# The second expert's row list behind the first transposes, the search's second round ahead of the first up product, and the unread products moved

### What is the reference?

```python
xf = x.reshape(n_tok, h)                       # 4096 x 256
Sm = softmax(xf @ Wr + br, axis=-1)            # 4096 x 8
G_t, idx_t = top_k(Sm.T, n_tok // E)           # 512 tokens of each expert
tokens = xf[idx]                               # gather of rows
mid = silu(einsum('keh,ehf->kef', tokens, Wu) + bu)       # up product
out = einsum('kef,efh->keh', mid, W_down) + b_down        # down product
y = zeros_like(xf).at[idx].add(G[..., None] * out)        # scatter-add
x = layernorm(x + y)
```

### What does the change do?

The second list moves behind the transposes of expert 0, and its one-hot is made in four pieces that are waited for one by one. The search's first round and the count of its second go ahead of it, and the guess of its third round too; the second round's count was behind the second up block. Of the five unread products behind the first list four remain, the one behind the first count is dropped, and the transposes now have one before each of the second, third and fourth tile (512, 256 and 512 columns) instead of one before the third alone. The second list's wait now counts four pieces, and later lists' waits are shifted to match.

```diff
 def lists(e):                                   # TensorE
-    if e:
-        pe.wait_ge(s_hot, e + FIRSTS)
+    if e > 1:
+        pe.wait_ge(s_hot, e - 1 + 2 * FIRSTS)
     for s in range(NT):
-        if e == 0 and s % (NT // FIRSTS) == 0:
-            pe.wait_ge(s_hot, s // (NT // FIRSTS) + 1)
+        if e < 2 and s % (NT // FIRSTS) == 0:
+            pe.wait_ge(s_hot, FIRSTS * e + s // (NT // FIRSTS) + 1)
 ...
 def turn(e):                                    # TensorE
     for k in range(KT):
         if e == 0:
-            if k == KT // 2:
-                warm(1, BLK // 2)
+            if k:
+                warm(1, BLK // 2 if k == KT // 2 else BLK)
             pe.wait_ge(s_first[k], 16)
 ...
 def expert(e):                                  # TensorE
-        if e == 0 and f == 1:
-            count_second(1)
 ...
 lists(0)
-warm(5, BLK)
+warm(4, BLK)
+count_second(0)
+turn(0)
+count_second(1)
 lists(1)
-turn(0)
-count_second(0)
-warm(1, BLK // 2)
 ...
 def spread(e):                                  # VectorE
-    pieces = 1 if e else FIRSTS
+    pieces = 1 if e > 1 else FIRSTS
 ...
 def expert(e):                                  # VectorE
             for r in range(2 + 4 * e, 4 + 4 * e):
-                guess(r)
+                if r > 2:
+                    guess(r)
                 settle(r)
 ...
 dve.wait_ge(s_sv2, 1)
+guess(0)
+settle(0)
+guess(1)
 spread(1)
-guess(0)
+settle(1)
+gates(0)
 numbers(1)
-settle(0)
-gates(0)
-guess(1)
+guess(2)
 spread(2)
-settle(1)
```

### Where does the old version spend its time?

One profiled execution on the slowest core, in us unless ns is written; L12 is line 12 of the kernel. 1 busy time (PEld: TensorE's weight loads), 2 busy tenths in 40 slices (PEclk: granted clock), 3 DMA queues, 4 the chain that ended last, 5 costly groups with the idle time before them and its releaser, 6 DMA issues.

```text
span 413.9 us, 5760 instructions
## 1 busy us (share of the span) xinstructions
PE 354.0 (86%) x1699; PEld 243.4 (59%) x1699; DVE 236.3 (57%) x867; ACT 149.5 (36%) x358; POOL 171.5 (41%) x259
## 2 busy tenths in 40 slices
PE   8999999999998992115989999999999999999800
PEld 6878886666776661002636758485767667474600
DVE  0776567576788998887856475623040404946140
ACT  2333332345676895431023041312213040956000
POOL 0040025001458897000531363607445367577772
PEclk9999999999999997555969999999999999999965
DMA  8864634600033555990120273606544369966220
GB/s 253 266 224 145 209 116 141 225 17 2 26 105 128 170 183 185 35 127 16 37 68 2 56 133 108 118 6 146 128 102 59 90 98 354 346 194 214 91 86 36
DMA packets 50400, 52.17 MB, mean 126 GB/s; under 512 B 12305, under 2 KB 43202, under 8 KB 50370
## 3 DMA queue, kind: packets, MB, share of 16 engines
q1 hardware_dynamic: 44418, 40.67, 34.5%
q0 software_dynamic: 5952, 11.15, 12.3%
HBM read 33.84 MB, written 17.96 MB: 125 GB/s over the span
## 4 chain that ended last, share of the span: by engine, by line
PE 56%; POOL 14%; DVE 14%; issue 7%; DMA 5%; ACT 1%; POOLq 0%; DVEq 0%; SPq 0%; ACTq 0%
PE ps L831 11%; PE ps L868 11%; PE ps L634 7%; PE ps L658 6%; PE ps L650 5%; PE ps L803 3%; PE ps L731 3%; POOL heads L1589 2%; DVE qexp L1107 2%; POOL rstd L1515 2%; DMA heads<-ysum,idx 2%; PE ps L744 2%; DMA ysum<-yb,idx 2%; DVE heads L1297 2%; PE ps L874 2%
## 5 line engine op out<-in xcount | busy, mean ns | idle before, releaser
L1557 POOL DMA_INDIRECT xg<-table,idx x32 | 32.3, 1008 | 82.1 <-DVE idx L1234 47.6
L1446 ACT ACTIVATE ht_all<-ps,bup_s 128x512 f32<-128x512 f32 x40 | 27.4, 684 | 90.0 <-PE ps L831 90.0
L1564 POOL DMA_INDIRECT ysum<-yb,idx x20 | 34.3, 1715 | 29.2 <-DVE yb L1266 24.6
L831 PE MATMUL ps<-xgt,wup_s 128*128 128x512 f32 x80 | 37.8, 629 | 0.1
L868 PE MATMUL ps<-ht_all 128*128 128x256 f32 x160 | 36.3, 382 | 0.0
L868 PE MATMUL ps<-wdn_s,ht_all 128*128 128x256 f32 x160 | 36.2, 381 | 0.0
L831 PE MATMUL ps<-xgt,ht_all 128*128 128x512 f32 x80 | 35.9, 600 | 0.0
L634 PE MATMUL ps<-wqkv_s,heads 128*128 128x264 f32 x128 | 33.7, 412 | 0.7 <-DMA heads<-xt 0.7
L744 PE MATMUL ps<-wp_s,turned 128*128 128x264 f32 x128 | 33.7, 385 | 0.0
L868 PEld LDWEIGHTS ps<-ht_all 128*128 128x128 f32 x160 | 29.8, 190 | 5.1 <-issue 1.4
L868 PEld LDWEIGHTS ps<-wdn_s,ht_all 128*128 128x128 f32 x160 | 29.8, 190 | 4.4 <-issue 0.7
(11 more groups left out here) (205 smaller groups left out, 667.8 us busy)
## 6 DMA issues: line engine op xcount, KB each, us to landing
h_all<-x SPq DMA_DIRECT2D x8, 512.0 KB, 5.3
ht_all<-xtq SPq DMA_DIRECT2D x8, 512.0 KB, 3.7
table<-x SPq DMA_DIRECT2D x32, 128.0 KB, 1.7
ysum<-x SPq DMA_DIRECT2D x32, 128.0 KB, 1.8
h_all<-ysum SPq DMA_DIRECT2D x8, 512.0 KB, 8.9
out<-h_all SPq DMA_DIRECT2D x8, 512.0 KB, 4.1
heads<-xt SPq DMA_DIRECT2D x7, 512.0 KB, 3.9
wdn_s<-wdn SPq DMA_DIRECT2D x4, 640.0 KB
```

The costliest lines, as they stand in the source:

```text
L831: mm = pe.matmul(ps[:, f % 2, :], wups[e // GS % 2][:, c, f * P:(f + 1) * P], xgt[:, c, :], start=(c == 0), stop=(c == C - 1))
L1446: act.activation(mid[:, f, :], ps[:, f % 2, :], ACT.Silu, bias=bup_s[:, e // GS, f:f + 1]).then_inc(s_mid, 1)
L1557: pool.indirect_dma_start(out=xg[:, e % 2, j, :], out_offset=None, in_=table[:, :], in_offset=bass.IndirectOffsetOnAxis(ap=idx[:, e, j:j + ...
L1564: pool.indirect_dma_start(out=ysum[:, :], out_offset=bass.IndirectOffsetOnAxis(ap=idx[:, e, j:j + 1], axis=0), in_=yb[:, j, :], in_offset= ...
```

### What were the times without the change?

| what | value |
|---|---|
| median of 3 runs | 415.73 us |
| the three runs | 416.31, 414.55, 415.73 us |
| the profiled execution's own time | 415.69 us |
| its span | 413.9 us |
| mean granted TensorE clock | 0.929 of full |
| TensorE matmul busy | 354.0 us (86% of the span) |
| VectorE busy | 236.3 us (57%) |
| GpSimd busy | 171.5 us (41%) |

### What was expected?

TensorE was taken to bound the kernel around the change, and ahead of it the arrival of the first expert's rows. Terms of 0.7 and 2.26 us gave 2.96, taken as 2.7 us off: 413.0 us, range 411.9 to 416.0.

### What happened to the run time?

Run time went down by 0.5%.

The changed kernel takes 413.72 us, the median of 20 executions, where the kernel before took 415.45 us in 20 executions beside it. The ratio is 0.995 with a 95% interval of 0.9929 to 0.9971: about half a per cent faster. The ratio and its interval leave out executions more than 1.5% above the fastest of their kernel, four of the changed kernel's twenty among them (415.65 to 417.26 us), while the two medians are those of all twenty and have a ratio of 0.9958. The profiled execution gained more than the median: it took 412.99 us, where the one before took 415.69 us, and its span is 411.2 us after 413.9 us.

A forecast was written before the change was run, and what follows sets the result against it.

The forecast's parts named there:

- The main cause: First up products of expert 0: the clock stays at 2.4 GHz, so the first eight matmuls lose 2.26 us.
- The rows land earlier: Second row gather, 2.17 us, shrinks toward 0.95; the last rows land about 1.2 us earlier, near 207.6 us.
- The start of the up products: Behind the moved second list, which ends near 210.1 us: the up products start only 0.7 us earlier.
- the path of the forecast: Second list waits for its comparison, which follows two search rounds and ends near 209.4 us; list ends near 210.1 us.
- The sum of 2.96 us: Up to expert 0's first up products: 0.7 us from the earlier start plus 2.26 us from the clock.
- The second expert's gather: Gather of the second expert's rows: starts some 4 us later, with room until its transposes at 225 us.
- the clock stays: First up products: filled waits keep 2.4 GHz, the expected case, forecast 413.0 us; 0.54 for faster.
- the clock falls: During the moved list, 417.2 us, or as the up products begin, about 415.2 us; 0.08 slower, 0.38 same.
- The other side: Moved second list: runs at 1.2 GHz, up products start 1.5 us later, giving 417.2 us; 0.08 for slower.
- the milder case: Start of the up products: clock falls only there, about 415.2 us, no change; 0.38 for the same.

### Why was the prediction nearly right, and where it fell short?

**The main cause: the clock stayed at 2.4 GHz over the first up products.** The prediction took 2.26 us for this, from eight up matmuls of 5.80 us, most of it at 1.2 GHz, and eight of 3.54 us in the trace before. In the first trace of the change the sixteen took 6.97 us instead of 9.34 us, 2.37 us less, at a granted clock of 1.00 throughout, where it had been 0.50 from shortly after 208 us to shortly after 215 us. That the cause is the unread products between the transposes, and not the order, is shown by taking the two added ones out: with the order of the change, but only 256 columns between the transposes as before it, the clock fell just after 207.5 us, the sixteen matmuls took 9.11 us, and the kernel took 415.04 us, a ratio of 0.9999 (0.9975 to 1.0023) to the kernel before. Its twelve executions all had a mean granted clock of 0.925 or less, where 20 of 32 of the changed kernel had 0.930 or more. Filling the waits alone, in the old order, gave 0.9972 (0.9944 to 0.9999), and all its twelve executions had 0.927 or more.

In the traces, one of each kernel, the two parts add up. The second expert's transposes started 0.87 us earlier with the order alone, 2.37 us with the filling alone and 2.91 us with both; counted from the end of the first list it is 0.87, 2.47 and 3.17 us. In the times this is not settled: the intervals of the filling alone and of both together (0.995 and, in a second set of executions, 0.9956) overlap.

The Trainium skill, page "TensorE: Matmul & The Clock Gate", section "What's actually happening", says that the array is throttled by default and that activity releases it, at one of only two rates. The traces agree with the two rates: windows in which the clock did not change stand at 0.50 or 1.00. In a later trace of the changed kernel, though, the clock fell in a window in which TensorE was recorded as busy throughout (1.00 us of 1.00 us, clock 0.85), so a busy record alone did not go with a released clock.

**The rows land earlier.** The prediction saw the second gather's issue shrink from 2.17 us to about 0.95 once the second list's comparison was no longer beside it. It took 0.96 us, and the fourth rows were there by 207.86 us instead of 208.85 us. On the other side of the change, the comparison that moved to 213.38 us (2.29 us) has a gather of 3.05 us beside it. Both stretched gathers end 0.8 us behind the end of their comparison (204.51 after 203.67 us, 216.48 after 215.67 us). The Trainium skill, page "SBUF — State Buffer", section "SBUF: two separate sides", describes such a stall: VectorE and GpSimd share a pair of ports that one instruction holds until it ends, and a VectorE instruction with two inputs in SBUF blocks a GpSimd instruction there that reads SBUF. The trace fits this, as the comparison has two tensors as inputs and the gather takes its row numbers from one; the port itself no row shows.

**The start of the up products: the size was right, the path only in part.** 0.7 us was forecast, because the moved list would wait for its comparison. The up products started 0.52 us earlier in the trace, at 210.27 us. Counted from the end of the first list it is 0.78 us (10.76 us before, 9.98 us after); the first list itself ended 0.26 us later in this execution, since the clock had risen later ahead of it. But the list hardly waited. It began at 208.23 us, right behind the last transposes and 1.3 us before its comparison ended (209.55 us), no gap of TensorE shows in it, and its 2.04 us lie within the 1.84 to 2.09 us of other lists in the traces of this kernel. The transposes with their unread products and the list's own time set the start nearly alone. That the size held is luck in part: these ended the list 0.72 us behind the comparison, where the path of the forecast would have ended it too (0.7 us behind).

**The lead carries on.** The sum of 2.96 us stood as 2.91 us at the transposes of the second expert and still as 2.91 us when the fifth expert's down products ended; the span fell by 2.7 us, as forecast. The second expert's gather started 3.6 us later (210.94 after 207.31 us), and no wait for its rows followed, as forecast too.

**The step that fell short: one state of the clock for all executions.** The prediction weighed "the clock stays" against "the clock falls" as if one of them held for the kernel. The median of 413.72 us lies 0.7 us above the 413.0 us forecast, well inside the range, and the gain of 1.7 us is less than the 2.7 us of the traced execution, because it differs by execution. Of 32 executions 20 had a mean granted clock of 0.930 or more, with a median of 412.74 us, and 12 had 0.922 to 0.927, with 415.56 us. Two further traces, at 0.927 and 0.924, show where it goes. In one the first sixteen up matmuls took 8.67 us, and twenty down matmuls behind the fifth expert's list took 6.02 us instead of 4.42. In the other the sixteen took 6.97 us, but the clock fell behind two later lists, where eight transposes took 1.49 us instead of 0.93, and two sets of twenty down matmuls took 5.44 and 6.11 us instead of 4.32 and 4.42 us. These rows come to 3.30 and 3.37 us, near the 2.8 us between the medians of the two groups. So an execution can lose the gain at the place of the change, and it can lose as much at places that the change doesn't touch. The share of each is not settled by two traces. One more unread product ahead of the second list left only one of twelve executions under 0.928, but put five at 0.928 and gave no better median (414.32 us); its trace lost the clock behind the fifth expert's list, where down products took 6.11 us.

The same page of the Trainium skill, in the same section, says that the point of the transition differs between runs of one kernel, as the monitor runs freely and does not start anew with the kernel. The traces agree: the clock rose 2.6 to 3.2 us ahead of the end of the first list in four traces of the changed kernel, and 5.4 us ahead of it in the trace before, whose code up to that list is the same.

**The other side had the wrong price.** The prediction's case for a slower kernel was that the clock falls during the moved list, that the list then runs at half speed, and that the up products start 1.5 us later than before, for 417.2 us. When the clock did fall there, with the filling taken out, the list took 1.94 us at a granted clock of 0.50, against 2.04 us at 1.00 in the changed kernel. Counted from the end of the first list, the up products started 0.26 us later than in the changed kernel (10.24 after 9.98 us), still 0.52 us earlier than in the kernel before. What is lost then is above all the matmuls' time, 2.14 us, and the kernel ends level with the one before: 415.04 us, near the 415.2 us of the milder case, a clock that falls as the up products begin.

### What carries over to other kernels?

Where a run of dense matmuls follows waits for data, look at the granted clock of its first microseconds before looking at the order of the work: here about 2 us hung on what TensorE did in waits of less than a microsecond, and moving a list, a search round and the arrival of rows brought 0.87 us in a trace, and nothing that the times resolve, without the filling. Compare the mean granted clock of many executions, not only that of one trace: a repair can hold at its place in one execution and be lost there, or at another place, in the next. And before adding filling at one place, count the other places of the same form, as an added product delayed the up products by its own 0.86 us and gave no better median.

### What did the runs show of the hardware that was not expected?

- The clock can fall while TensorE is recorded as busy without a gap: behind a list of 32 small matmuls it fell from 1.00 to 0.85 and 0.50 in windows in which TensorE was recorded as busy for 1.00 us of each 1.00 us.
- Such a list takes the same time at either clock: 1.94 us at a granted 0.50 and 2.04 us at 1.00. Matmuls of 512 columns do not: eight took 5.80 us with the clock at 0.50 for most of it, and 3.54 us at 1.00.
- Executions of the changed kernel spread by 6.2 us in one set of twelve (410.33 to 416.50 us) and by 7.8 us in one of twenty (409.47 to 417.26 us). Their mean granted clock lies between 0.922 and 0.936, with the shortest execution at 0.936 and the longest at 0.923.
